# A row spread to all partitions: through a scratch row in DRAM and not by transposes on TensorE

## The chip, the core and the metric

One core of a Trainium2 chip runs the whole program. The metric is the device time of one execution in microseconds, over several runs. The profile is of one execution: TensorE is PE (its weight loads PEld), VectorE DVE, ScalarE ACT, GpSimd POOL, SyncE SP.

## The reference

A graph layer over 16 batches of 512 nodes with 256 features, a residual and a layer norm. Per batch, cut to what matters:

```python
Xw = X @ Wv + bv
sj = Xw @ aw[:d, 0]
si = Xw @ aw[d:, 0]
e = leaky_relu(sj[:, None, :] + si[:, :, None] + ab[0], negative_slope=0.2)
alpha = A * exp(e)
transition = alpha / (sum(alpha, axis=-1, keepdims=True) + 1e-12)
H, Xk = 0, X
for k in range(3):
    H = H + Xk @ Wk[k] + bk[k]
    Xk = transition @ Xk
x = layernorm(x + relu(H))
```

si is one number per node and sj another; e needs, for each pair of nodes, one of each.

## The kernel before

A batch's nodes are four tiles of 128. The kernel works with the transposed alpha (node j on the partitions, node i along the row), so that it can be the stationary operand of both hops. The number sj is then one per partition, which an instruction takes as a scalar operand, and si is a row of 512 that must stand in every partition.

Each fp32 product is made of three matmuls on a high and a low part (fp32r), so PE does, per batch: features B (x times Wk[0], with the columns for sj and si folded in, 4 tiles), features A (x times Wk[2] and Wk[1], 4 tiles), the transposes of x and adj, hop 1 and hop 2 (4 tiles each, 12 matmuls per tile).

The batches are pipelined by hand. In `iteration(b, n, m)`, with n = b + 1 and m = b + 2, every engine has a written order. PE (line 371): hop 1 of b, tiles 0 and 1; `spread_si(n)`; hop 1, tiles 2 and 3; features A of n, tile by tile, each of the first three with a turn of adj of n behind it; the turns of x of m; the last turn of adj; then hop 2 of b and features B of m in turns. Engines meet only through semaphores, and each engine's queue is served in order.

The path of si: features B leave si as column SI of `feat_ps`; DVE's `keep_xw0` (line 559) adds the bias and writes it to `xw0` in SBUF, one number per partition and tile. PE's `spread_si` (line 302) waits until all four tiles of that are there (`feat_out`) and transposes each column, broadcast to 128 columns, into a PSUM bank (`xt_ps`, for the first batch `hop_ps`): after that every partition holds the row. ACT's `slope_si` (line 447) multiplies it by 0.2 into `si_slope`, and DVE's `score` (line 574) takes si_slope, the scalar of sj, and the row itself from PSUM. ACT's `exponential` (452), DVE's `make_alpha` (584), ACT's `high_alpha` (457) and POOL's `low_alpha` (791) follow.

Around it stand, on ACT (line 477): `high_g1(b, 0)`, `slope_si(n)`, `high_g1(b, 1)`, exponential 0, `high_g1(b, 2)`, exponential 1, `high_g1(b, 3)`, `high_g2(n, 0)`, exponential 2, `high_g2(n, 1)` and on. On DVE: `leave_hop1(b, 0)`, `leave_hop1(b, 1)`, score 0, `leave_hop1(b, 2)`, score 1, `leave_hop1(b, 3)`, score 2, `low_g2(n, 0)`, score 3, alpha 0, `low_g2(n, 1)` and on. The features A have two PSUM banks, so PE's `features_a(n, 2)` (line 298) waits for `low_g2(n, 0)` and `features_a(n, 3)` for `low_g2(n, 1)`:

```python
pe.wait_ge(feat_out[t % 2], 4 * n.at + 2 + t // 2)
split_product(feat_ps[:, t % 2, 0:WA], 0, WA, n, t).then_inc(featA_done, 1)
```

SP issues all loads of x and adj and the stores of the result. `replace(n)` waits for the last turn of adj of batch n, loads the adj of n + 2, waits for the copy of x's residual and loads the x of n + 2; `store(b)` waits for the normalised batch b. In the loop `replace(b)` and `store(b - 2)` alternate.

Of the kernel before, what the change touches and what calls it, by code (L numbers as in the profile page):

```python
# [10 lines left out]
P = 128  # L31
# [29 lines left out]
def gnn_resnorm(nc, x, adj, Wv, bv, aw, ab, Wk, bk, out):  # L61
# [11 lines left out]
    with ExitStack() as ctx:  # L73
        def sb(name, shape, dt=F32):
            return ctx.enter_context(nc.sbuf_tensor(name, shape, dt))
# [4 lines left out]
        def sem(name):  # L80
            return ctx.enter_context(nc.semaphore(name))
# [34 lines left out]
        g2_low = sb("g2_low", [P, NT, D], F32R)  # L116
        si_slope = sb("si_slope", [P, N])
# [48 lines left out]
        featA_done = sem("featA_done")  # L166
        si_spread = sem("si_spread")
# [33 lines left out]

        x_d = x.rearrange("b (t p) d -> b p t d", p=P)
# [5 lines left out]
        def si_rows(n):  # L208

            return hop_ps[:, 1, :] if n is FIRST else xt_ps[:, 0, :]  # L210
# [11 lines left out]
        def _(sp):  # L222
# [3 lines left out]
            def load_a(n):  # L226
                sp.dma_start(a_in[:, n.slot], a_d[n.at]).then_inc(a_loaded[n.slot], 16)
# [9 lines left out]

            def store(b):
                sp.wait_ge(normalised, NT * (b.at + 1))
                sp.dma_start(out_d[b.at], y[:, b.slot]).then_inc(stored[b.slot], 16)  # L240
# [8 lines left out]
            load_a(batch(1))  # L249
            replace(batch(0))  # L250
            replace(batch(1))
            with sp.Fori(1, B // 2 - 1) as i:
                for ahead in range(2):
                    replace(in_loop(i, ahead))
                    store(in_loop(i, ahead - 2))
            for b in range(B - 4, B - 1):
                store(batch(b))
# [10 lines left out]
        def _(pe):  # L268
# [32 lines left out]

            def spread_si(n):


                pe.wait_ge(feat_out[0], 4 * n.at + 2)
                pe.wait_ge(feat_out[1], 4 * n.at + 2)
                for t in range(NT):
                    mm = pe.transpose(si_rows(n)[:, t * P:(t + 1) * P],  # L308
                                      xw0[:, n.slot, t, SI:SI + 1].to_broadcast([P, P]), ident[:, :])
                mm.then_inc(si_spread, 1)  # L310
# [60 lines left out]
            def iteration(b, n=None, m=None):  # L371
                hop1(b, 0)
                hop1(b, 1)
                if n:
                    spread_si(n)
# [31 lines left out]
            spread_si(FIRST)  # L407
# [26 lines left out]
        def _(act):  # L434
# [10 lines left out]
            def slope_si(n):  # L445
                act.wait_ge(si_spread, n.at + 1)
                act.mul(si_slope[:, :], si_rows(n), SLOPE).then_inc(si_sloped, 1)  # L447
# [429 lines left out]
```

## Time and profile before

| | us |
|---|---|
| median of 3 runs | 392.1 (390.06 to 393.7) |
| span of the profiled execution, first to last instruction | 391.4 |
| PE busy | 377.2 |
| DVE busy | 298.7 |
| ACT busy | 217.8 |
| POOL busy | 157.9 |

The profiled execution is known by its span alone; it lies 0.7 us under the median of the runs. Busy times are of instructions; a semaphore wait or the issue of a DMA is not counted as busy. The granted TensorE clock is a share of full speed: 1.0 is 2.4 GHz and 0.5 is 1.2 GHz; its mean over the span is 0.981. The chain that ended last is followed back from the last instruction, at each step to what released it.

### The profile page before, as it was taken

The numbers are of one execution on the slowest core, as the hardware profiler recorded it, in microseconds if no ns is written. First come the engines' busy times: TensorE is split into PE (matmuls) and PEld (weight loads), VectorE is DVE, ScalarE is ACT, GpSimd is POOL, SyncE is SP. The second block draws the span as 40 slices with busy tenths as digits, with TensorE's granted clock in tenths as the row PEclk, the third lists the DMA queues.
The fourth block names the chain that finished last, engine by engine and source line by source line (L and its number), as shares of the span: only waits on it lengthen the run. The fifth ranks groups of instructions, "written<-read, shape, count | busy, mean of one in ns | idle before, by whom it ended". The sixth has DMA issues, their size and how long they took to land.

```text
span 391.4 us, 7974 instructions
## 1 busy us (share of the span) xinstructions
PE 377.2 (96%) x2773; PEld 354.1 (90%) x2773; DVE 298.7 (76%) x763; ACT 217.8 (56%) x451; POOL 157.9 (40%) x203
## 2 busy tenths in 40 slices
PE   5799999999999999999999999999999999999993
PEld 4679899999989999998999999899999989999893
DVE  0767787877778778777887877788787778878785
ACT  2264817647384664738467373746737375673832
POOL 2314434445342454534245353424535352453512
PEclk9589999999999999999999999999999999999999
DMA  7604050512406051140604114060411506001013
GB/s 222 247 2 162 2 161 3 180 36 74 144 2 214 0 167 47 64 150 0 214 0 157 57 42 172 0 214 0 148 66 30 184 0 214 0 0 56 1 55 107
DMA packets 26846, 35.18 MB, mean 90 GB/s; under 512 B 1069, under 2 KB 18480, under 8 KB 26832
## 3 DMA queue, kind: packets, MB, share of 16 engines
q1 hardware_dynamic: 26192, 34.34, 25.9%
q10 hardware_dynamic: 560, 0.52, 0.6%
q0 software_dynamic: 80, 0.13, 0.2%
q8 instruction: 8, 0.13, 0.1%
q14 instruction: 6, 0.05, 0.0%
HBM read 26.61 MB, written 8.39 MB: 89 GB/s over the span
## 4 chain that ended last, share of the span: by engine, by line
PE 93%; DVE 4%; DMA 2%; ACT 0%; issue 0%; POOLq 0%; SPq 0%; DVEq 0%; POOL 0%
PE feat_ps L289 12%; PE feat_ps L291 12%; PE feat_ps L290 12%; PE hop_ps L333 8%; PE hop_ps L335 8%; PE hop_ps L334 8%; PE hop_ps L350 7%; PE hop_ps L354 7%; PE hop_ps L351 7%; PE adj_ps L317 7%; PE xt_ps L278 3%; DMA wv_sb<-in_L_gnn_Wv_dram 2%; PE xt_ps L308 2%; DVE scratch L722 1%; DVE dots L740 1%; DVE xt_low L554 0%
## 5 line engine op out<-in xcount | busy, mean ns | idle before, releaser
L791 POOL TENSOR_TENSOR alpha_low<-alpha,alpha_high 128x512 fp32r<-128x512 f32 x63 | 82.2, 1317 | 82.8 <-ACT alpha_high L457 82.8
L289 PE MATMUL feat_ps<-w_high,xt_high 128*128 128x260 f32 (+1 forms) x256 | 92.7, 362 | 3.0 <-DVE w_low L731 1.9
L291 PE MATMUL feat_ps<-w_high,xt_low 128*128 128x260 f32 (+1 forms) x256 | 88.0, 344 | 0.0
L290 PE MATMUL feat_ps<-w_low,xt_high 128*128 128x260 f32 (+1 forms) x256 | 87.8, 343 | 0.0
L463 ACT CAST g_high<-g 128x256 fp32r<-128x256 f32 x64 | 25.9, 405 | 93.5 <-DVE g L603 92.1
L333 PE MATMUL hop_ps<-g_high,alpha_high 128*128 128x258 f32 x256 | 73.9, 289 | 0.0
L335 PE MATMUL hop_ps<-g_high,alpha_low 128*128 128x258 f32 x256 | 72.6, 284 | 0.0
L334 PE MATMUL hop_ps<-g_low,alpha_high 128*128 128x256 f32 x256 | 72.0, 281 | 0.0
L350 PE MATMUL hop_ps<-g_high,alpha_high 128*128 128x256 f32 x248 | 70.5, 284 | 0.0
L354 PE MATMUL hop_ps<-g_low,alpha_high 128*128 128x256 f32 x248 | 69.1, 279 | 0.0
L351 PE MATMUL hop_ps<-g_high,alpha_low 128*128 128x256 f32 x248 | 69.0, 278 | 0.0
L786 POOL TENSOR_TENSOR g_low<-g,g_high 128x256 fp32r<-128x256 f32 x60 | 44.2, 739 | 34.5 <-ACT g_high L463 33.4
L289 PEld LDWEIGHTS feat_ps<-w_high,xt_high 128*128 128x128 f32 x256 | 49.5, 193 | 7.1 <-issue 2.8
L565 DVE TENSOR_TENSOR g_low<-feat_ps,g_high 128x256 fp32r<-128x256 f32 x64 | 27.2, 425 | 36.1 <-ACT xw L443 33.8
L291 PEld LDWEIGHTS feat_ps<-w_high,xt_low 128*128 128x128 f32 x256 | 49.3, 193 | 5.6
L452 ACT ACTIVATE expo<-expo,xw 128x512 f32<-128x512 f32 x64 | 46.5, 731 | 12.6 <-DVE expo L574 12.6
L290 PEld LDWEIGHTS feat_ps<-w_low,xt_high 128*128 128x128 f32 x256 | 49.7, 194 | 2.9
L457 ACT CAST alpha_high<-alpha 128x512 fp32r<-128x512 f32 x64 | 40.5, 633 | 15.3 <-DVE alpha L584 15.3
L334 PEld LDWEIGHTS hop_ps<-g_low,alpha_high 128*128 128x128 f32 x256 | 48.6, 190 | 0.0
L333 PEld LDWEIGHTS hop_ps<-g_high,alpha_high 128*128 128x128 f32 x256 | 48.3, 189 | 0.0
L335 PEld LDWEIGHTS hop_ps<-g_high,alpha_low 128*128 128x128 f32 x256 | 48.2, 188 | 0.0
L574 DVE SCALAR_TENSOR_TENSOR expo<-si_slope,xw,xt_ps 128x512 f32<-128x512 f32 x60 | 44.4, 740 | 3.9 <-ACT si_slope L447 3.9
(78 smaller groups left out, 686.9 us busy)
## 6 DMA issues: line engine op xcount, KB each, us to landing
a_in<-in_adj_dram SPq DMA_DIRECT2D x16, 1024.0 KB, 5.3
x_in<-in_x_dram SPq DMA_DIRECT2D x16, 512.0 KB, 3.6
out_dram<-y SPq DMA_DIRECT2D x15, 512.0 KB, 3.1
w_raw<-in_L_gnn_Wk_dram SPq DMA_DIRECT2D x2, 256.0 KB, 8.1
aw_row<-in_L_gnn_aw_dram ACTq DMA_DIRECT2D x1, 256.0 KB, 5.2
w_raw<-in_L_gnn_Wk_dram ACTq DMA_DIRECT2D x1, 256.0 KB, 6.9
wv_sb<-in_L_gnn_Wv_dram SPq DMA_DIRECT2D x1, 256.0 KB, 8.0
out_dram<-y SPq DMA_DIRECT2D x1, 256.0 KB, 2.2
```

The lines of the kernel that those rows point to most:

```text
L289: pe.matmul(ps, xh, w_high[:, dt, c0:c1], start=(dt == 0), stop=False)
L290: pe.matmul(ps, xh, w_low[:, dt, c0:c1], start=False, stop=False)
L291: mm = pe.matmul(ps, xl, w_high[:, dt, c0:c1], start=False, stop=(dt == DT - 1))
L333: pe.matmul(ps[:, 0:D + 2], ah, g2_high[:, j, :], start=(j == 0), stop=False)
L334: pe.matmul(ps[:, 0:D], ah, g2_low[:, j, :], start=False, stop=False)
L335: mm = pe.matmul(ps[:, 0:D + 2], al, g2_high[:, j, :], start=False, stop=(j == NT - 1))
L350: pe.matmul(ps, ah, g1_high[:, j, :], start=(j == 0), stop=False)
L351: pe.matmul(ps, al, g1_high[:, j, :], start=False, stop=False)
L354: mm = pe.matmul(ps, ah, g1_low[:, j, :], start=False, stop=(j == NT - 1))
L452: act.activation(expo[:, j, :], expo[:, j, :], ACT.Exp, bias=xw0[:, n.slot, j, SJ:SJ + 1]).then_inc(expo_done, 1)
L574: dve.scalar_tensor_tensor(out=expo[:, j, :], in0=si_slope[:, :], scalar=xw0[:, n.slot, j, SJ_REST:SJ_REST + 1], in1=si_rows(n), op0=ALU.a ...
L791: pool.tensor_tensor(alpha_low[:, n.slot, j, :], alpha[:, j, :], alpha_high[:, n.slot, j, :].bitcast(F32), ALU.subtract).then_inc(alpha_sp ...
```

## The change

PE no longer transposes si. SP issues two transfers per batch: the column of si from `xw0` (128 partitions, 4 tiles, single elements of 4 B) to a row of 512 in DRAM, and, once that has landed, that row broadcast to 128 partitions of `si_row` in SBUF, one slot for each of two batches. ACT's `slope_si` waits for the second transfer, and `slope_si` and `score` read `si_row`. SP's loop is written out, with `spread_si(b + 1)` behind `store(b - 2)`.

```diff
+        si_row = sb("si_row", [P, 2, N])
...
+        si_d = nc.dram_tensor("si_nodes", (2, N), F32, kind="Internal").ap()
...
-            return hop_ps[:, 1, :] if n is FIRST else xt_ps[:, 0, :]
+            return si_row[:, n.slot, :]
...
+            def spread_si(n):
+
+                sp.wait_ge(feat_out[0], 4 * n.at + 2)
+                sp.wait_ge(feat_out[1], 4 * n.at + 2)
+                after(sp, si_spread, 16 * (n.at - 1))
+                sp.dma_start(si_d[n.slot].rearrange("(t p) -> p t", p=P),
+                             xw0[:, n.slot, :, SI],
+                             allow_slow_non_contiguous=True).then_inc(si_written, 16)
+                sp.wait_ge(si_written, 16 * (n.at + 1))
+                sp.dma_start(si_row[:, n.slot, :], si_d[n.slot].partition_broadcast(P)).then_inc(si_spread, 16)
...
+            spread_si(FIRST)
             replace(batch(0))
+            spread_si(SECOND)
             replace(batch(1))
-            with sp.Fori(1, B // 2 - 1) as i:
-                for ahead in range(2):
-                    replace(in_loop(i, ahead))
-                    store(in_loop(i, ahead - 2))
-            for b in range(B - 4, B - 1):
+            spread_si(batch(2))
+            for b in range(2, B - 2):
+                replace(batch(b))
+                store(batch(b - 2))
+                spread_si(batch(b + 1))
+            store(batch(B - 4))
+            spread_si(LAST)
+            for b in range(B - 3, B - 1):
                 store(batch(b))
...
-            def spread_si(n):
-
-
-                pe.wait_ge(feat_out[0], 4 * n.at + 2)
-                pe.wait_ge(feat_out[1], 4 * n.at + 2)
-                for t in range(NT):
-                    mm = pe.transpose(si_rows(n)[:, t * P:(t + 1) * P],
-                                      xw0[:, n.slot, t, SI:SI + 1].to_broadcast([P, P]), ident[:, :])
-                mm.then_inc(si_spread, 1)
...
                 hop1(b, 0)
                 hop1(b, 1)
-                if n:
-                    spread_si(n)
                 hop1(b, 2)
                 hop1(b, 3)
...
                 features_b(FIRST, t)
-            spread_si(FIRST)
             pe.wait_ge(wa_split, 1)
...
-                act.wait_ge(si_spread, n.at + 1)
+                act.wait_ge(si_spread, 16 * (n.at + 1))
                 act.mul(si_slope[:, :], si_rows(n), SLOPE).then_inc(si_sloped, 1)
```

## Rows read from the trace of the kernel before

**Rows 1.** The page, its first lines and part 1: span, busy us by engine.

```profile
span 391.4 us, 7974 instructions
PE 377.2 (96%) x2773; PEld 354.1 (90%) x2773; DVE 298.7 (76%) x763; ACT 217.8 (56%) x451; POOL 157.9 (40%) x203
```

**Rows 2.** The page, part 4: the chain that ended last, by engine.

```profile
PE 93%; DVE 4%; DMA 2%; ACT 0%; issue 0%; POOLq 0%; SPq 0%; DVEq 0%; POOL 0%
```

**Rows 3.** That chain in order of time: start us, us, what.

```profile
20.62 1.09 PE hop_ps L308 x4
...
174.30 0.44 PE xt_ps L308 x4
...
197.23 0.44 PE xt_ps L308 x4
```

**Rows 4.** Timeline of DVE in one batch: start us, us, instruction [idle before].

```profile
172.26 0.43 DVE L559 TENSOR_TENSOR xw<-feat_ps,bias_row 128x260 f32<-128x260 f32 x1
...
179.74 0.42 DVE L565 TENSOR_TENSOR g_low<-feat_ps,g_high 128x256 fp32r<-128x256 f32 x1 [0.54 <-ACT xw L443]
...
181.56 0.42 DVE L565 TENSOR_TENSOR g_low<-feat_ps,g_high 128x256 fp32r<-128x256 f32 x1
```

**Rows 5.** Timeline of ACT in the same batch.

```profile
174.78 0.60 ACT L447 ACTIVATE si_slope<-xt_ps 128x512 f32<-128x512 f32 x1 [0.45 <-PE xt_ps L308]
...
178.58 0.41 ACT L463 CAST g_high<-g 128x256 fp32r<-128x256 f32 x1
179.06 0.37 ACT L442 CAST g_high<-feat_ps 128x256 fp32r<-128x256 f32 x1
...
187.64 0.62 ACT L457 CAST alpha_high<-alpha 128x512 fp32r<-128x512 f32 x1 [0.95 <-DVE alpha L584]
...
189.13 2.07 ACT L468 ACTIVATE y<-y,shift,inv_std 128x256 f32<-128x256 f32 x4
```

**Rows 6.** Timeline of PE in the same batch: the third and fourth tile of features A.

```profile
181.04 0.48 PE L289 MATMUL feat_ps<-w_high,xt_high 128*128 128x512 f32 x1
...
182.87 0.48 PE L289 MATMUL feat_ps<-w_high,xt_high 128*128 128x512 f32 x1
```

**Rows 7.** Timeline of SP in the same batch.

```profile
191.36 0.40 SPq L240 DMA_DIRECT2D out_dram<-y  x1
```

**Rows 8.** DMA issues of the whole program: count, KB each, median us to landing.

```profile
a_in<-in_adj_dram SPq DMA_DIRECT2D x16, 1024.0 KB, 5.3
x_in<-in_x_dram SPq DMA_DIRECT2D x16, 512.0 KB, 3.6
out_dram<-y SPq DMA_DIRECT2D x15, 512.0 KB, 3.1
...
aw_row<-in_L_gnn_aw_dram ACTq DMA_DIRECT2D x1, 256.0 KB, 5.2
...
out_dram<-y SPq DMA_DIRECT2D x2, 128.0 KB, 1.8
```

**Rows 9.** Timeline of DVE at the start.

```profile
20.05 0.43 DVE L559 TENSOR_TENSOR xw<-feat_ps,bias_row 128x260 f32<-128x260 f32 x1 [0.87 <-PE feat_ps L291]
...
23.91 0.42 DVE L565 TENSOR_TENSOR g_low<-feat_ps,g_high 128x256 fp32r<-128x256 f32 x1
```

**Rows 10.** Timeline of ACT at the start.

```profile
21.75 0.60 ACT L447 ACTIVATE si_slope<-hop_ps 128x512 f32<-128x512 f32 x1 [7.40 <-PE hop_ps L308]
```

**Rows 11.** Timeline of PE at the start, up to the first batch's third tile.

```profile
7.28 1.22 PE L278 MATMUL xt_ps<-ident,x_in 128*128 128x128 f32 x8 [2.91 <-DMA x_in<-in_x_dram]
...
17.05 0.58 PE L289 MATMUL feat_ps<-w_high,xt_high 128*128 128x260 f32 x1 [0.79 <-DVE xw L559]
...
24.76 0.48 PE L289 MATMUL feat_ps<-w_high,xt_high 128*128 128x512 f32 x1
```

**Rows 12.** Stretches of 1 us: busy by engine, granted clock (PEclk), DMA share, GB/s.

```profile
8.00:9.00 1.00, 0.97 (x5) 0.63 (x4) 0.00 (x0) 1.00 (x3) 0.00 (x0) 0.55 0.94 307
...
21.00:22.00 1.00, 1.00 (x6) 0.96 (x5) 0.00 (x0) 0.25 (x1) 0.00 (x0) 0.62 0.00 0
```

More of the change, by code:

```diff
@@ L166, in gnn_resnorm @@
         featA_done = sem("featA_done")
+        si_written = sem("si_written")
         si_spread = sem("si_spread")
```

## The prediction

> **What bounds the kernel now.** I read the page's busy shares first, then the chain of work that ended last, then that chain in order of time, and then one batch of the middle engine by engine. TensorE (PE) is busy for 96% of the span [rows 1] and 93% of the chain that set the end is PE's own instructions [rows 2]: apart from the start, PE waits for nobody. In order of time the chain repeats every 22.93 us (197.23 - 174.30), and in each period there is one piece of 0.44 us, the four transposes of line 308 that spread si; the first batch's copy of it costs 1.09 us [rows 3]. These pieces lie on the path, so taking them away can give at most 15 x 0.44 + 1.09 = 7.7 us. Everything else depends on when si now arrives.
>
> **What waits for si.** I follow batch n's si in the iteration of batch b = n - 1. The last of the four additions into xw0 (line 559) ends at 172.26 + 0.43 = 172.69 [rows 4]. The transposes follow, and ScalarE (ACT) starts si_slope at 174.78 [rows 5]. Behind si_slope, ACT has in its queue the casts of g1 for tiles 1 to 3, two exponentials and then the copies of features A's tile 0; it leaves g1's tile 3 at 178.58 + 0.41 = 178.99 and makes g2_high from 179.06 [rows 5]. VectorE (DVE) has, behind three scores and two more exits of hop 1, g2_low of tile 0 from 179.74 to 180.16 [rows 4]. From the start of si_slope to the end of g2_low that is 5.38 us, and ACT's queue stands tight over it: g1's tile 3 ends 0.07 us before g2_high begins, so nothing in between can be squeezed out. PE's features_a(n, 2) overwrites the bank that g2_low reads, so it waits for g2_low; in the kernel before it starts at 181.04 [rows 6]. The cover is thus 181.04 - 180.16 = 0.88 us, less about 0.05 for the signal, 0.83 us. The rest of hop 1, features A's tiles 0 and 1 and two turns of adj need nothing that stands behind si, so PE runs up to that place and stops there.
>
> **The change, part by part.** Removed: 0.44 us of PE per batch for 15 batches, 1.09 us in the first. ACT's si_slope and DVE's scores read SBUF and no longer PSUM: I cost that at nothing, because the cast from SBUF of the same shape (0.62 us) and si_slope from PSUM (0.60 us) [rows 5] lie 0.02 us apart, and both engines have waits that would take it up.
>
> Added: SP waits for the same 172.69, issues a store of 512 separate elements of 4 B to DRAM, waits until it has landed, issues a broadcast load of 256 KB, and ACT waits for that. On SP's queue the pair stands behind batch b's two loads and the store of an earlier batch. One period later that store is issued at 191.36 [rows 7], so here at 168.43; such stores land 3.1 us later [rows 8], at 171.53, and nothing of it is in the way at 172.69. Behind the pair stands only the next batch's load of adj, which waits for the turns of adj at the end of features A. An SP wait costs 0.16 us: ACT's normalisation ends at 189.13 + 2.07 = 191.20 [rows 5] and SP's store follows at 191.36 [rows 7].
>
> The two landings are the unknown. Store: 128 KB in 128 pieces lands after 1.8 us, 512 KB in 512 pieces after 3.1 [rows 8], so a piece of 1 KB adds 1.3 / 384 = 0.0034 us and the fixed part is about 1.4. If a piece of 4 B cost nothing, the store would take 1.4; it is not shown that any lands below 1.8, so 1.8 is the lower end. If such a piece cost twice a 1 KB piece, 1.4 + 512 x 0.0068 = 4.9 is the upper end. I take 3.1, the row with as many pieces. Load: 512 KB lands after 3.6 us and 1024 KB after 5.3 [rows 8], so 256 KB would by the same line take 3.6 - 0.85 = 2.75; that is my value. Lower end 1.8 again, upper end 5.2, the time of the broadcast of aw, of the same size and shape, though in the rush of the start [rows 8].
>
> The Trainium skill ("DMA: Bandwidth & Descriptors", section "Anatomy of one DMA — SWDGE (gpsimd) path") gives a fit, for DMAs that GpSimd issues, of about 2.0 us fixed and the bytes at 436 GB/s. It would make the store 2.0 and the load 2.6, 1.25 us less than my pair, and the whole about 445 us by an estimate. Its "Rules for kernel authors" say that a strided last dimension lowers to one descriptor per element, which speaks against such a store; no row here shows one.
>
> si_slope can then start at 172.69 + 0.16 + 3.1 + 0.16 + 2.75 + 0.05 = 178.91, 4.13 us later than before. Of these 0.83 are covered, so features_a(n, 2) starts 3.30 us later than before, and since PE would now reach it 0.44 us sooner, PE stands still there for 3.74 us. After it the order repeats with the same distances: DVE's g2_low of tile 1 starts 181.56 - 179.74 = 1.82 us after that of tile 0 [rows 4] and PE comes to its next wait 182.87 - 181.04 = 1.83 us later [rows 6], so the later waits bring nothing more, and nothing gives it back, as PE was full to begin with. 15 x 3.30 = 49.5 us.
>
> First batch: the addition ends at 20.05 + 0.43 = 20.48 [rows 9]; si_slope moves from 21.75 [rows 10] to 20.48 + 6.22 = 26.70. g2_low of tile 0 comes after two scores only; it ends at 23.91 + 0.42 = 24.33, so 2.58 us lie in between [rows 9, 10], or about 2.46 without the wait for PE that is in it. So features_a(0, 2) moves from 24.76 [rows 11] to 26.70 + 2.46 + 0.05 = 29.21: 4.4 us.
>
> Clock: PE stood still for 2.91 us before 7.28 [rows 11], and the granted clock fell from 2.4 to 1.2 GHz about 8.1 (0.55 in 8 to 9, [rows 12]), 0.8 us after the work had resumed. It rose at about 21.8 (0.62 in 21 to 22 [rows 12]), after 4.7 us of almost unbroken work from 17.05 [rows 11]. The new stall is longer than that gap. Its price lies between nothing (the clock stays) and half of 4.7 = 2.35 us per stall (it falls each time and rises no sooner). I take 1.2, half of it, for 16 stalls: 19 us. No row shows a gap of such length in steady work, so this is the weakest term.
>
> Sum: the profiled span of 391.4 + 49.5 + 4.4 + 19 = 464.3 us. The span is 0.7 us under the median of the runs shown (392.1); with that the forecast is 465 us.
>
> **Rivals.**
> 1. The stall comes, and the clock stays: a gap in steady work is not one after a cold start. 465 - 19 = 446 us. For it: PE is full on both sides of the gap.
> 2. The clock falls at every stall for the full 4.7 us: 16 x 2.35 = 38 in place of 19, 484 us. For it: a gap of 2.91 us did it. The Trainium skill ("TensorE: Matmul & The Clock Gate", "HAM oscillation") describes a loop in which each wait for a DMA has the next burst of matmuls start at 1.2 GHz, every time. The one gap of the trace agrees with it.
> 3. Small pieces are slow, or 128 readers of one row are: with 4.9 or with 5.2 in place of my value, some 2 us more per batch, 16 x 2 = 32 more: 497 us, and 515 with rival 2's clock. Against it: no row of 4 B pieces stands alone.
> 4. Both transfers are near the shortest landing of the trace: 1.8 + 1.8 is 2.25 us less, 16 x 2.25 = 36 less, and the gap of 1.5 us leaves the clock alone: 446 - 36 = 410 us.
> 5. Other side: the round trip hides, and PE keeps its 0.44 us: 392.1 - 7.7 = 384 us. si_slope may be 0.83 us late, or 0.39 with the transposes gone if PE is not to wait at all. That needs store and load together within 2.55 us for no loss (5.85 - 3.30 = 2.55) and 2.1 for the full gain. The shortest single landing of the trace is 1.8 [rows 8], so two in series need 3.6. Nothing speaks for it.
>
> **How the numbers follow.** My forecast of 465 has a chance of 0.35; the clock stays (446) 0.23; it falls each time (484) 0.2; slow pieces (497 to 515) 0.11; short landings (410 to 425) 0.08; hidden 0.03. Leaving out hidden, most of the short landings and half of the slow ones gives 425 to 505. A measurement of this kernel can tell about 1% from no change. Faster by over 1% is 0.02 (of the hidden case), within 1% is 0.02 (0.01 of the hidden case and 0.01 of the short landings, where the round trip only just turns), and slower 0.96.
>
> **What would show it.** Right: the period between two passes of the same line grows from 22.9 to about 26 us or more; PE has one gap of 3 to 4 us per batch, ahead of line 289's third tile, put down to DVE's g2_low (line 565); ACT's si_slope waits for a DMA; SP shows a store and a load per batch, landing in about 3.1 and 2.75 us. The clock term: stretches of granted clock 0.5 after the gaps, mean below 0.98. Wrong: PE without gaps; a gap at another place, such as the adjacency's turns or hop 2; landings outside 1.8 to 5.2; a store of y or a load of the next batch still under way when the pair is issued, so that the pair waits in the DMA queue.

## The result and the profile after

The changed kernel takes 601.6 us (median of 4 runs, 600.2 to 602.4) against 391.5 us for the kernel before on the same chip: a ratio of 1.537, 95% interval 1.531 to 1.543. The forecast of 465 us and its range of 425 to 505 lie far below it.

The page of the kernel after: its first line, then the chain that ended last, by engine and by line.

```profile
span 600.6 us, 7753 instructions
...
PE 40%; DMA 39%; DVE 13%; ACT 4%; issue 3%; POOL 0%; DVEq 0%; POOLq 0%; SPq 0%
DMA si_nodes<-xw 26%; DMA si_row<-si_nodes 12%; PE feat_ps L288 7%; PE feat_ps L289 6%; PE feat_ps L290 6%; PE hop_ps L340 5%; PE hop_ps L339 5%; PE hop_ps L343 5%; DVE expo L560 3%; PE adj_ps L306 3%; PE xt_ps L277 2%; DVE g L589 2%; ACT si_slope L433 2%; DVE h L602 1%; DVE y L612 1%
```

The span has grown by 209 us, and PE's share of the chain has fallen from 93% [rows 2] to 40%. The two new transfers now hold 38% of it, the store twice as much as the load.

The chain in order of time, one batch (start us, us, what):

```profile
263.58 0.44 DVE xw L545
264.07 9.05 DMA si_nodes<-xw
...
273.14 5.14 DMA si_row<-si_nodes
278.30 0.64 ACT si_slope L433
...
283.12 0.44 DVE g_low L551
283.61 0.80 PE feat_ps L288
```

This is the chain that the prediction followed: the addition, the store, the load, si_slope, g_low of tile 0, the third tile of features A. Only two of its pieces have another size. The store's 9.05 us and the load's 5.14 us stand where 3.1 and 2.75 were put in. The whole program agrees (queue, count, KB, median us from issue to landing):

```profile
out_dram<-y SPq DMA_DIRECT2D x15, 512.0 KB, 3.1
si_row<-si_nodes SPq DMA_DIRECT2D x16, 256.0 KB, 5.0
...
si_nodes<-xw SPq DMA_DIRECT2D x16, 2.0 KB, 9.1
```

The store of y beside it, with 256 times the bytes, lands after 3.1 us as before [rows 8]. PE stands at the forecast place in every batch. The waits of the whole program (us in total, times, longest) and PE's timeline (idle before in brackets):

```profile
PE feat_ps L288 <- DVE g_low L551: 182.6, 16, 14.0
```

```profile
247.11 0.79 PE L288 MATMUL feat_ps<-w_high,xt_high 128*128 128x512 f32 x1 [11.55 <-DVE g_low L551]
...
283.61 0.80 PE L288 MATMUL feat_ps<-w_high,xt_high 128*128 128x512 f32 x1 [11.45 <-DVE g_low L551]
...
287.04 0.78 PE L288 MATMUL feat_ps<-w_high,xt_high 128*128 128x512 f32 x1
```

After the stall a matmul takes 0.80 us and not 0.48 [rows 6], and the fourth tile comes 287.04 - 283.61 = 3.43 us after the third, not 1.83: half clock. Stretches of the kernel after (us, then busy of PE, PEld, DVE, ACT, POOL, then granted clock, DMA share, GB/s) show when it fell, when it rose, and what the store did:

```profile
251.00:252.00 1.00, 1.00 (x4) 0.71 (x4) 0.77 (x2) 0.24 (x1) 0.69 (x1) 0.50 0.00 0
252.00:253.00 1.00, 1.00 (x7) 0.82 (x6) 0.00 (x0) 0.10 (x1) 0.60 (x1) 0.98 0.00 0
...
265.00:265.25 0.25, 0.25 (x5) 0.25 (x4) 0.20 (x1) 0.01 (x1) 0.25 (x1) 1.00 0.84 7
...
265.50:273.00 7.50, 6.66 (x46) 5.79 (x44) 0.81 (x3) 0.14 (x1) 1.27 (x4) 1.00 0.00 0
273.00:276.25 3.25, 0.00 (x0) 0.00 (x0) 0.00 (x0) 0.00 (x0) 0.00 (x0) 0.95 0.00 0
276.25:278.00 1.75, 0.00 (x0) 0.00 (x0) 0.00 (x0) 0.00 (x0) 0.00 (x0) 0.50 0.38 150
```

The clock falls from 2.4 to 1.2 GHz near the end of the stretch 273.00 to 276.25, while PE stands still, and the work after a stall runs at 0.50; after the stall that ends at 247.11 it is back up by the stretch that begins at 252. The store's packets are done by 265.5: the DMA engines were busy for 84% of the quarter of a microsecond from 265.00, and hardly outside it. Then nothing moves for 7.5 us, and the load is issued at 273.14. Its first data move at about 276.25, 3.1 us later.

**Where the time went.** SP's timeline, one pass of the store's line and the same 13 batches later:

```profile
82.71 0.37 SPq L226 DMA_DIRECT2D si_nodes<-xw  x1
...
551.71 0.36 SPq L226 DMA_DIRECT2D si_nodes<-xw  x1
```

That is 551.71 - 82.71 = 469.0 us, 36.08 a batch against 22.93 before [rows 3]: 13.15 more. In the batch shown it is 283.61 - 264.02 = 19.59 from the end of the addition to features A's third tile, against 181.04 - 172.69 = 8.35 before [rows 4, 6]: 11.24 of the 13.15. The other 1.9 is the half clock, as far as these rows show. In the first batch the third tile starts at 34.91 and not at 24.76 [rows 11]: 10.2. Sum: 15 x 13.15 + 10.2 = 207, of the 209.

### The profile page after: what moved, and what is told of

It is laid out like the page before. It is cut to its first block, busy times and chain, and to the rows that moved or that the text cites. A ratio compares the mean times of both kernels' runs of the same rounds, so it can differ in the third digit from the quotient of the medians.

```text
span 600.6 us, 7753 instructions
## 1 busy us (share of the span) xinstructions
PE 406.5 (68%) x2709; PEld 372.2 (62%) x2709; DVE 294.7 (49%) x763; ACT 216.5 (36%) x451; POOL 162.5 (27%) x203
## 4 chain that ended last, share of the span: by engine, by line
PE 40%; DMA 39%; DVE 13%; ACT 4%; issue 3%; POOL 0%; DVEq 0%; POOLq 0%; SPq 0%
DMA si_nodes<-xw 26%; DMA si_row<-si_nodes 12%; PE feat_ps L288 7%; PE feat_ps L289 6%; PE feat_ps L290 6%; PE hop_ps L340 5%; PE hop_ps L339 5%; PE hop_ps L343 5%; DVE expo L560 3%; PE adj_ps L306 3%; PE xt_ps L277 2%; DVE g L589 2%; ACT si_slope L433 2%; DVE h L602 1%; DVE y L612 1%
## 5 line engine op out<-in xcount | busy, mean ns | idle before, releaser
L288 PE MATMUL feat_ps<-w_high,xt_high 128*128 128x260 f32 (+1 forms) x256 | 105.2, 411 | 183.2 <-DVE g_low L551 182.6
L288 PEld LDWEIGHTS feat_ps<-w_high,xt_high 128*128 128x128 f32 x256 | 55.7, 217 | 192.1 <-DVE g_low L551 186.4
L560 DVE SCALAR_TENSOR_TENSOR expo<-si_slope,xw,si_row 128x512 f32<-128x512 f32 x64 | 47.5, 745 | 200.9 <-ACT si_slope L433 200.9
L772 POOL TENSOR_TENSOR g_low<-g,g_high 128x256 fp32r<-128x256 f32 x60 | 48.7, 812 | 210.1 <-ACT g_high L449 209.0
L289 PE MATMUL feat_ps<-w_low,xt_high 128*128 128x260 f32 (+1 forms) x256 | 97.8, 382 | 0.0
L290 PE MATMUL feat_ps<-w_high,xt_low 128*128 128x260 f32 (+1 forms) x256 | 97.5, 381 | 0.0
L433 ACT ACTIVATE si_slope<-si_row 128x512 f32<-128x512 f32 x16 | 10.1, 629 | 206.1 <-DMA si_row<-si_nodes 206.1
L322 PE MATMUL hop_ps<-g_high,alpha_high 128*128 128x258 f32 x256 | 72.6, 284 | 0.0
L290 PEld LDWEIGHTS feat_ps<-w_high,xt_low 128*128 128x128 f32 x256 | 55.4, 216 | 8.0
L289 PEld LDWEIGHTS feat_ps<-w_low,xt_high 128*128 128x128 f32 x256 | 56.4, 220 | 4.2
```

The costliest lines, as they stand in the source:

```text
L288: pe.matmul(ps, xh, w_high[:, dt, c0:c1], start=(dt == 0), stop=False)
L289: pe.matmul(ps, xh, w_low[:, dt, c0:c1], start=False, stop=False)
L290: mm = pe.matmul(ps, xl, w_high[:, dt, c0:c1], start=False, stop=(dt == DT - 1))
L322: pe.matmul(ps[:, 0:D + 2], ah, g2_high[:, j, :], start=(j == 0), stop=False)
L560: dve.scalar_tensor_tensor(out=expo[:, j, :], in0=si_slope[:, :], scalar=xw0[:, n.slot, j, SJ_REST:SJ_REST + 1], in1=si_rows(n), op0=ALU.a ...
L772: pool.tensor_tensor(g1_low[:, t, :], g1[:, t, :], g1_high[:, t, :].bitcast(F32), ALU.subtract).then_inc(g1_split, 1)
```

## The experiments

**Two theories of the slow landings.** One is traffic: the new transfers land late because of what moves beside them, and they disturb the others. The other is the form: a store of single elements, or a broadcast of one row, is slow by itself. The first kernel is the kernel before, with unused transfers of several shapes issued by SP, which alone waits for them.

```diff
+            def probe(kind):
+                column = probe_col[:, :, SI]
+                if kind == "row":
+                    d = sp.dma_start(row_d.rearrange("(t p) -> p t", p=P), column, **slow)
+                elif kind == "apart64":
+                    d = sp.dma_start(a64_d.rearrange("(t p) e -> p t e", p=P)[:, :, 0], column, **slow)
...
+                d.then_inc(probed[kind], 16)
+                sp.wait_ge(probed[kind], 16 * probe_count[kind])
...
                 replace(batch(b))
                 store(batch(b - 2))
+                for kind in PLAN[b - 2]:
+                    probe(kind)
```

> The kernel before, si still spread by PE. SP adds, behind each store of y, two or three transfers that nobody uses, each waited for by SP alone: the store of 512 single elements of 4 B as the change makes it (row_dram), the same 512 elements each to a line of 64 B (apart64_dram) or 512 B (apart512_dram) of its own, to SBUF (probe_turn), 128 pieces of 16 B (packed_dram), 4 pieces of 512 B (lines_dram), one piece of 2 KB (line_dram); and loads of 256 KB: the broadcast of the row just written (L284), of a row of adj that nobody writes (L286), and 128 different rows (L288). Theory A, small writes that share lines of DRAM are confirmed late: row 7 to 11 us, apart 2 to 3, SBUF 2, packed 3 to 5, lines and line 2. Theory B, single elements are slow wherever they go: row, apart and SBUF all 7 to 11, packed and lines 2. Theory C, any small write to DRAM is late: all stores to DRAM 7 or more, SBUF 2. Loads: theory D, reading one row 128 times is slow: both broadcasts 5, different rows 2.75; theory E, only a fresh row is slow: the first broadcast 5, the other two 2.75. The time itself: 391 in all theories, since nobody waits; if the traffic hurts, 395 or more.

Measured: 392.3 us, ratio 1.0024 (1.0000 to 1.0048). The transfers cost the kernel 0.5% at most. SP's timeline shows a row store, and the next issue, which waits for its landing; below it, from the list of DMA issues, the store of the same 512 elements with a line of its own for each.

```profile
76.51 0.50 SPq L263 DMA_DIRECT2D row_dram<-probe_col  x1
88.07 0.33 SPq L277 DMA_DIRECT2D probe_in<-row_dram  x1
```

```profile
apart_dram<-probe_col SPq DMA_DIRECT2D x4, 2.0 KB, 3.1
```

The row store took 88.07 - 76.51 = 11.6 us here, and 8.6 and 11.0 in its other two copies. The same number of elements set 64 or 512 B apart landed after 2.9 to 3.6. The same elements into SBUF landed after 2.8 to 3.2, and 2 KB in larger pieces after 1.1 to 3.7. Traffic falls as the main cause, and so does the single element as such: what is slow is the row, where its elements stand close together. Of the loads, the broadcast of an old row of adj landed after 3.0 to 3.4, 128 different rows after 2.5 to 2.6, and the row just written after 3.1 and 4.1. The first transfer of each group stood directly behind the store of y, so its time still holds some of that store's tail.

**Is it the arrival that costs, or something else of the change?** If the round trip alone is to blame, a kernel with the same transfers whose ACT does not need them at once must lose nearly nothing. ACT waits for the row of the batch before and uses that (the result is thus of the wrong row).

```diff
-            return si_row[:, n.slot, :]
+            return si_row[:, 0 if n is FIRST else 1 - n.slot, :]
...
-                act.wait_ge(si_spread, 16 * (n.at + 1))
+                act.wait_ge(si_spread, 16 if n is FIRST else 16 * n.at)
```

> The changed kernel, but ACT's si_slope waits for the broadcast of the batch before and uses that batch's row (the first batch its own), so each round trip has a whole batch of time. Values of si are thus those of another batch. Theory, the loss is the latency alone: PE has no stall after the first batch and keeps its 0.44 us, 391.5 - 6.6 + 11 to 14 for the first batch's stall = 396 to 399. Rival, the traffic, SP's waits or the reads of SBUF in place of PSUM cost something in steady work: a period above 22.5 us, 405 or more.

Measured: 398.8 us, ratio 1.0215 (1.0190 to 1.0241), inside what the theory gave. SP's timeline has two batches 226.24 - 203.75 = 22.49 us apart, 0.44 less than before: PE's four transposes are gone and nothing takes their place. The waits of the whole program show the one stall left, that of the first batch.

```profile
203.75 0.37 SPq L226 DMA_DIRECT2D si_nodes<-xw  x1
...
226.24 0.37 SPq L226 DMA_DIRECT2D si_nodes<-xw  x1
```

```profile
PE feat_ps L288 <- DVE g_low L551: 12.8, 1, 12.8
```

So the lateness of si is the whole loss of the loop, and the transposes' 0.44 us a batch are a real gain. It is over the kernel before all the same, as the first batch, which has no earlier row to use, pays 12.8 us and 15 x 0.44 = 6.6 come back.

**Which of the two transfers.** The store is left out, and the broadcast reads a row of adj, which is old data (the row is then not si).

```diff
-                sp.dma_start(si_d[n.slot].rearrange("(t p) -> p t", p=P),
-                             xw0[:, n.slot, :, SI],
-                             allow_slow_non_contiguous=True).then_inc(si_written, 16)
-                sp.wait_ge(si_written, 16 * (n.at + 1))
-                sp.dma_start(si_row[:, n.slot, :], si_d[n.slot].partition_broadcast(P)).then_inc(si_spread, 16)
+                sp.dma_start(si_row[:, n.slot, :], adj[3, 5].partition_broadcast(P)).then_inc(si_spread, 16)
```

> The changed kernel without the store: SP issues the broadcast at the same place, from a row of adj, so si is not what it should be. Theory D, a broadcast of one row lands after 5.0 us whatever row it is: si_slope starts 172.69 + 0.16 + 5.0 + 0.05 = 177.90, 3.1 us later than before, 2.3 us per batch over the cover, 15 x 2.3 + 3.4 = 38 and 429 us with the clock at 2.4 GHz, 467 if each stall of 2.7 us costs 2.35 more. Theory E, only a fresh row is slow, 2.75 us: about 393.

Measured: 395.8 us, ratio 1.0116 (1.0080 to 1.0151). The DMA issues and the waits:

```profile
si_row<-in_adj_dram SPq DMA_DIRECT2D x16, 256.0 KB, 3.1
```

```profile
PE feat_ps L284 <- DVE g_low L547: 6.6, 13, 2.3
```

128 readers of one row land after 3.1 us; it is only a row just written that takes 5.0. And a single trip of 3.1 us nearly hides: PE waits 2.3 us in the first batch and (6.6 - 2.3) / 12 = 0.36 in each of the 12 others. The prediction's chain gives 172.69 + 0.16 + 3.1 + 0.05 = 176.00 for si_slope, 1.22 late, which would have left a stall of 1.22 - 0.83 + 0.44 = 0.83. The cover was thus estimated some 0.5 us too small.

**The clock's part.** The kernel after, with 100 transposes of the identity on PE ahead of the third tile of features A, into a bank that is free there, so that PE does not stand still.

```diff
+            def keep_warm(transposes):
+                for _ in range(transposes):
+                    pe.transpose(xt_ps[:, 0, 0:P], ident[:, :], ident[:, :])
...
+                        if t == 2:
+                            keep_warm(100)
```

> The changed kernel with 100 transposes of the identity on PE, written to a PSUM bank that is free there, in front of features A's third tile: 100 x 0.109 = 10.9 us of work that nobody needs inside a stall of 11.45. Theory, the half clock after the stall costs 2.35 us per batch: the clock stays at 1.0, the period falls from 36.8 to about 34.5 and the time from 601 to 564 to 568. Rival, what comes after the stall is held by DVE and ACT and not by the clock: 601 again.

Measured: 562.2 us, ratio 1.438 (1.4355 to 1.4405), mean clock 0.979 against 0.832. PE's timeline after the filler has the full clock: the fourth tile stands 1.84 us behind the third, as before [rows 6].

```profile
232.93 0.50 PE L288 MATMUL feat_ps<-w_high,xt_high 128*128 128x512 f32 x1
...
234.77 0.48 PE L288 MATMUL feat_ps<-w_high,xt_high 128*128 128x512 f32 x1
```

SP's next store, on its timeline:

```profile
247.58 0.37 SPq L226 DMA_DIRECT2D si_nodes<-xw  x1
```

The period is (515.12 - 80.22) / 13 = 33.45 us, 2.63 less than that of the kernel after. Not all of that is the clock: the landings were shorter here too (8.3 and 4.7 in the medians; from store to si_slope 13.10 us in the mean over 16 batches, against 14.16), and the filler ran on for some 0.5 us after g_low was there in most batches. The way from features A's third tile to the next store holds neither. It is 247.58 - 232.93 = 14.65 us here (14.6 to 14.7 in the other batches of the loop), and 22.93 - 8.35 = 14.58 to the end of the addition in the kernel before. In the kernel after it is 264.07 - 247.11 = 16.96 in one batch, 16.0 to 17.5 in the others, and 16.6 in the mean. The half clock thus costs 2.0 us a batch, close to the 1.9 above: some 30 us of the 210.

**What makes the row store slow.** Four theories remained: elements that share a line of 64 B wait for one another; or a line of 512 B; or it is writes of different DMA engines into one line; or any piece under 512 B is slow. The second probe is again the kernel before with unused transfers, now behind the landed store of y. Beside the row (16 elements in 64 B) it stores 512 elements 8, 16 and 32 B apart, and a row in which each partition's four elements stand side by side (`pmajor`).

```diff
+         gap_d = {k: nc.dram_tensor(f"{k}_dram", (N, e), F32, kind="Internal").ap()
+                  for k, e in (("gapa", 2), ("gapb", 4), ("gapc", 8))}
...
+                elif kind == "gapa":
+                    d = sp.dma_start(gap_d[kind].rearrange("(t p) e -> p t e", p=P)[:, :, 0], column, **slow)
+                elif kind == "pmajor":
+                    d = sp.dma_start(pmajor_d.rearrange("(p t) -> p t", p=P), column, **slow)
```

> The kernel before with unused transfers behind the landed store of y, as in the first probe. Stores of 512 elements of 4 B: in a row (L265 here), 8 B apart (gapa), 16 B apart (gapb), 32 B apart (gapc), in a row but with each partition's four elements side by side (pmajor); 128 pieces of 16 B (packed), 4 of 512 B (lines), each followed by the broadcast of what was just written; twice the row's store is followed by a broadcast of another row and only then by its own. Theory, the writes that share a line of 64 B are done one after another: row (16 in a line) 8.5 to 11.5 us, gapa 5 to 6, gapb 3 to 4, gapc 2 to 3; pmajor as long as row, or, if only writes of different DMA engines get in each other's way, 2 to 3. packed 1.5 to 3, lines 1.2. The broadcast directly behind the row's store 3 to 5, its sum with the store about 14; behind another load 3.0, since the writes are then over; behind packed and lines 3.0. Rival, a line is 512 B: gapa, gapb and gapc as long as row.

Measured (one run): 391.0 us. From SP's timeline a row store, and the load issued on its landing:

```profile
78.61 0.37 SPq L261 DMA_DIRECT2D row_dram<-probe_col  x1
86.56 0.33 SPq L275 DMA_DIRECT2D probe_in<-row_dram  x1
```

The other stores, from the list of DMA issues (medians):

```profile
gapa_dram<-probe_col SPq DMA_DIRECT2D x2, 2.0 KB, 3.8
...
gapc_dram<-probe_col SPq DMA_DIRECT2D x2, 2.0 KB, 2.1
packed_dram<-probe_packed SPq DMA_DIRECT2D x2, 2.0 KB, 1.4
...
gapb_dram<-probe_col SPq DMA_DIRECT2D x2, 2.0 KB, 2.7
...
pmajor_dram<-probe_col SPq DMA_DIRECT2D x2, 2.0 KB, 7.2
```

The row took 86.56 - 78.61 = 7.95 us (8.07, 8.20 and 8.24 in its other copies). With 16, 8, 4 and 2 elements in 64 B the landing is 8.1, 3.8, 2.7 and 2.1 us: it falls with each doubling of the distance. The price by pieces falls, as all have 512 of them. So does a line of 512 B that is slow however many elements stand in it, as 16 or more stand in each at all of these spacings; a line of 512 B whose elements wait for one another in turn does not fall, as its count is halved with each step too. `pmajor` stays at 7.2, so the order is not the main matter; who sends is left open, as no row shows which DMA engine serves which partition. Packed into 128 pieces of 16 B the same 2 KB land after 1.4.

**How wide the line is.** A third probe of the same kind sets the elements four to 64 B, side by side in one half of it or 16 B apart, two to 64 B likewise, and one to 64 or 128 B; here each partition's four elements are neighbours.

```diff
+                if kind == "two_close":
+                    d = sp.dma_start(probe_d[kind].rearrange("p (a e) -> p a e", e=16)[:, :, 0:2],
+                                     column.rearrange("p (a b) -> p a b", b=2), **slow)
+                else:
+                    d = sp.dma_start(probe_d[kind].rearrange("p (a e) -> p a e", e=STEP[kind])[:, 0:NT, 0],
+                                     column, **slow)
```

> The kernel before, with unused stores on SP's queue behind the landed store of y, as in the second probe. The second probe left open whether the line in which 4 B elements wait for one another is of 64 or of 32 B: 2 elements in 64 B landed after 2.1 us, and an element with 64 B of its own after 1.9 in another kernel, which is too near to tell. Here the same 512 elements stand four in 64 B side by side (all in one half of 32 B) or 16 B apart (two in each half), two in 64 B side by side (one half) or 32 B apart (one in each half), and one in 64 or 128 B. Line of 64 B: the close and the spread arrangement land alike, four after about 2.7 us, two after 2.1, one in 64 B after 1.9 to 2.0. Line of 32 B: the close ones are slower, four close as eight in 64 B were, 3.8, against 2.7 spread; two close 2.7 against 2.1 spread; one in 64 B as two spread, 2.1. Line of 128 B: one in 64 B slower than one in 128 B by some 0.2 us. The kernel's own time stays at about 391 us.

Measured (one run): 391.7 us. The list of DMA issues (medians):

```profile
two_spread_dram<-probe_col SPq DMA_DIRECT2D x5, 2.0 KB, 3.1
four_close_dram<-probe_col SPq DMA_DIRECT2D x4, 2.0 KB, 2.9
four_spread_dram<-probe_col SPq DMA_DIRECT2D x4, 2.0 KB, 3.4
two_close_dram<-probe_col SPq DMA_DIRECT2D x4, 2.0 KB, 3.1
```

Close is no slower than spread, 2.9 against 3.4 and 3.1 against 3.1, so a line of 32 B falls. But 64 B isn't borne out either: one element to 64 B took 2.4 to 2.7 us in four copies, one to 128 B 2.0 to 2.1 in three, and two to 64 B take 3.1 here where they took 2.1 in the row's order. This arrangement has a price of its own, up to 1 us, that the count in a line doesn't explain. Four neighbours 4 B apart are not slow by themselves, either (2.9); what stands is that many 4 B elements crowded into a stretch of DRAM are. How wide that stretch is stays open: each wider spacing also spreads the whole store, from 2 KB in the row to 32 KB at 64 B, so these runs do not tell elements that share a line from a store that covers a short range.

**The spacing alone, in the changed kernel.** Each element gets 64 B of its own; the load, which would have to pick them out again, reads a row of adj in their place (the row is not si).

```diff
-        si_d = nc.dram_tensor("si_nodes", (2, N), F32, kind="Internal").ap()
+        si_d = nc.dram_tensor("si_nodes", (2, N, 16), F32, kind="Internal").ap()
...
-                sp.dma_start(si_d[n.slot].rearrange("(t p) -> p t", p=P),
+                sp.dma_start(si_d[n.slot].rearrange("(t p) e -> p t e", p=P)[:, :, 0],
...
-                sp.dma_start(si_row[:, n.slot, :], si_d[n.slot].partition_broadcast(P)).then_inc(si_spread, 16)
+                sp.dma_start(si_row[:, n.slot, :], adj[3, 5].partition_broadcast(P)).then_inc(si_spread, 16)
```

> The changed kernel with one address changed: each of the 512 elements goes to a line of 64 B of its own. Since they then form no row, the broadcast behind it reads a row of adj, so si is not what it should be; the waits and the number and size of the pieces are those of the changed kernel. Theory, the writes that share a line make the loss: store 2.0, load 3.1, so si_slope starts 0.06 + 2.0 + 0.16 + 3.1 + 0.05 = 5.4 us after the last addition, 3.3 us later than in the kernel before, 2.4 over the cover: 391 + 15 x 2.4 + 2 = 429 us with the clock up, up to 460 with 1.9 us of half clock per stall. Rival, 512 single elements are slow in this place wherever they go: store 8 or more, 500 us or more.

Measured: 442.7 us, ratio 1.1321 (1.1277 to 1.1365), mean clock 0.960. The DMA issues and the waits:

```profile
si_row<-in_adj_dram SPq DMA_DIRECT2D x16, 256.0 KB, 3.1
...
si_nodes<-xw SPq DMA_DIRECT2D x16, 2.0 KB, 1.9
```

```profile
PE feat_ps L288 <- DVE g_low L551: 38.0, 16, 4.4
```

As many elements, as many pieces, the same place in the queue: 1.9 us in place of 9.1, and 159 us off the time, the load's 1.9 us a batch among them. Behind the first batch's 4.4, PE waits (38.0 - 4.4) / 15 = 2.2 us a batch, where the prediction's chain with 1.9 and 3.1 put in gives 3.74 - 0.85 = 2.9.

**A row that can be read back.** GpSimd first gathers each partition's four numbers, the store writes 128 pieces of 16 B, and ACT and DVE read the row out of order, with a stride of 16 B.

```diff
-            return si_row[:, n.slot, :]
+            return si_row[:, n.slot, :].rearrange("p (q t) -> p t q", t=NT)
...
-                sp.dma_start(si_d[n.slot].rearrange("(t p) -> p t", p=P),
-                             xw0[:, n.slot, :, SI],
-                             allow_slow_non_contiguous=True).then_inc(si_written, 16)
+                sp.wait_ge(si_packed, n.at + 1)
+                sp.dma_start(si_d[n.slot].rearrange("(p t) -> p t", p=P),
+                             si_col[:, n.slot, :]).then_inc(si_written, 16)
...
-                act.mul(si_slope[:, :], si_rows(n), SLOPE).then_inc(si_sloped, 1)
+                act.mul(si_slope[:, :].rearrange("p (t q) -> p t q", t=NT), si_rows(n), SLOPE).then_inc(si_sloped, 1)
...
+                pool.tensor_tensor(si_col[:, n.slot, :], xw0[:, n.slot, :, SI], zeros[:, :],
+                                   ALU.add).then_inc(si_packed, 1)
```

> The changed kernel, but POOL first gathers the four numbers of each partition side by side (one operation of 0.2 us on 128 x 4), SP stores 128 pieces of 16 B, and the row has another order, which ACT and DVE read with a stride of 16 B. Theory, single elements that share lines make the loss: store 2.0, load 3.1, si_slope 0.25 + 0.16 + 2.0 + 0.16 + 3.1 + 0.05 after the addition, 3.6 us later than in the kernel before, 2.8 over the cover: 391 + 42 + 2 = 435 us with the clock up, 465 with some 1.9 us of half clock per stall. Rival, any write to DRAM and reading it back is that slow: 600. If DVE's reads with a stride take twice as long (score 740 to 1300 ns), 15 x 2 us more.

Measured: 489.0 us, ratio 1.248 (1.2436 to 1.2521). The DMA issues, then the groups by line (busy us, mean ns, idle before and what ended it):

```profile
si_row<-si_nodes SPq DMA_DIRECT2D x16, 256.0 KB, 4.0
...
si_nodes<-si_col SPq DMA_DIRECT2D x16, 2.0 KB, 1.4
```

```profile
L560 DVE SCALAR_TENSOR_TENSOR expo<-si_slope,xw,si_row 128x512 f32<-128x512 f32 x64 | 74.1, 1160 | 75.2 <-ACT si_slope L433 75.2
...
L433 ACT ACTIVATE si_slope<-si_row 128x512 f32<-128x512 f32 x16 | 17.9, 1122 | 75.2 <-DMA si_row<-si_nodes 75.2
```

The landings come to 1.4 + 4.0, near the 2.0 + 3.1 of the expectation. But the strided reads take a score from 745 ns in the kernel after to 1160 and si_slope from 629 to 1122, and both stand on the chain between the row and g_low. It is the case with the dearer reads of the expectation, and the order within the row has to be put right somewhere else.

**Early enough.** What is left is to ask for the row earlier than features B can give it. si is also x times one vector, Wv times the half of aw that belongs to si. From batch 2 on DVE forms it from x by four product-sums, one batch ahead; the packed store and the broadcast follow, and ACT makes a plain copy and si_slope at the end of the batch. PE has no transposes in the loop.

```diff
+            def dot_si(m, t):
+                dve.tensor_tensor_reduce(products[:, t, :], x_in[:, m.slot, t, :], wsi_row[:, :],
+                                         1.0, 0.0, ALU.mult, ALU.add,
+                                         si_col[:, m.slot, t:t + 1]).then_inc(si_dotted, 1)
...
+            def slope_ahead(m):
+                act.wait_ge(si_landed, 16 * (m.at - 1))
+                row = si_row[:, m.slot, :].rearrange("p (q t) -> p t q", t=NT)
+                act.copy(si_flat[:, :].rearrange("p (t q) -> p t q", t=NT), row)
+                act.mul(si_slope[:, :].rearrange("p (t q) -> p t q", t=NT), row, SLOPE).then_inc(si_sloped, 1)
```

> The kernel before, with si worked out one batch earlier: from batch 2 on DVE forms it directly from x (four products with a row of weights and sums, some 0.35 us each, put where DVE waited), SP sends 128 pieces of 16 B to DRAM and broadcasts them back while PE is in features A, and ACT makes si_slope and a plain copy of the row in its idle time at the end of the batch. PE has no transposes of si from batch 2 on. Theory, the round trip is free when it has a batch of time: period 22.93 - 0.44 = 22.5, 391.4 - 14 x 0.44 + 0.5 = 386 us. Rival, DVE's 1.4 us or ACT's 1.2 us push g2_low past PE: 391 or more, with PE waiting for g2_low.

Measured: 394.2 us, ratio 1.0065 (1.0043 to 1.0087): the stall is gone, and it is still a little slower. DVE's timeline, and PE's waits:

```profile
174.83 0.41 DVE L623 CUSTOM_DVE_ANT_0 products<-x_in,wsi_row 128x256 f32<-128x256 f32 x1
...
176.17 0.97 DVE L623 CUSTOM_DVE_ANT_0 products<-x_in,wsi_row 128x256 f32<-128x256 f32 x1
...
177.07 1.22 DVE L613 SCALAR_TENSOR_TENSOR expo<-si_slope,xw,si_flat 128x512 f32<-128x512 f32 x1
...
184.51 1.46 DVE L623 CUSTOM_DVE_ANT_0 products<-x_in,wsi_row 128x256 f32<-128x256 f32 x1
```

```profile
PE feat_ps L313 <- DVE g_low L604: 4.9, 12, 0.6
```

The same product takes 0.41, 0.97 and 1.46 us, and a score from SBUF 1.22. Both have two operands in SBUF, and POOL's timeline shows what runs beside them:

```profile
176.12 1.62 POOL L842 TENSOR_TENSOR g_low<-g,g_high 128x256 fp32r<-128x256 f32 x2 [0.22 <-issue]
```

The product of 176.17 and the score of 177.07 both start while this pair of instructions is under way. DVE then delivers g_low late, and PE waits up to 0.6 us in 12 batches.

**The same, with the plain copy in PSUM.** ACT writes the row's copy into the bank that the transposes used before, so that a score reads one operand from PSUM again, and the second product moves behind the third exit of hop 1.

```diff
-            return si_flat[:, :]
+            return xt_ps[:, 0, :]
...
-                act.copy(si_flat[:, :].rearrange("p (t q) -> p t q", t=NT), row)
+                act.wait_ge(xt_split, DT * (m.at + 1))
+                act.copy(xt_ps[:, 0, :].rearrange("p (t q) -> p t q", t=NT), row)
...
-                    dot_si(m, 1)
...
+                    dot_si(m, 1)
```

> The kernel e7_ahead, with two things moved so that DVE's operands don't both come from SBUF while POOL works: ACT writes the plain copy of the row to the free PSUM bank, where the score read it before, and the second of DVE's four products stands behind the third exit of hop 1, where POOL pauses. Theory, e7_ahead lost its 0.44 us per batch to products of 0.97 to 1.46 us in place of 0.41 and to a first score of 1.22 in place of 0.74, all beside POOL's work: now products near 0.45 and scores 0.74, period 22.5 us, 386 us. Rival, DVE is too full for four more operations wherever they stand: 391 to 394 as before.

Measured: 386.6 us against 390.6, ratio 0.9883 (0.9844 to 0.9923): 1.2% faster than the kernel before. The scores among the groups by line:

```profile
L613 DVE SCALAR_TENSOR_TENSOR expo<-si_slope,xw,xt_ps 128x512 f32<-128x512 f32 x60 | 44.3, 738 | 0.0
```

The scores are back at 738 ns. The products still take 824 in the mean, not the 0.4 of an undisturbed one, but where they stand now PE does not wait for them: SP's stores of the row stand 227.22 - 204.74 = 22.48 us apart, the period of the kernel whose row came early enough for nothing.

## Why the prediction was wrong

**The step that failed** is the sentence "I take 3.1, the row with as many pieces", with its upper end of 4.9 for the store: the store's landing was 9.1 us. Rival 3 had thought of it, but its price was bounded by the number of pieces ("if such a piece cost twice a 1 KB piece"), and the number is not what counts. The rows that it was read from are stores of y: their pieces are of 1 KB, and none has small ones side by side. The load was put at 2.75 with an upper end of 5.2, and it measured 5.0: inside its bounds, at the wrong end. A broadcast of old data is 3.1, close to the value taken.

With the right two sizes the prediction's own sum comes near. From the store's issue to si_slope it had 3.1 + 0.16 + 2.75 + 0.05 = 6.06 us, and 14.16 was measured: 8.1 more, 16 x 8.1 = 130 over the 465, which is 595. With the clock at 2.0 in place of 1.2, 16 x 0.8 = 13 more, it is 608 for a measured 601.6.

Point by point:

- *PE bounds the kernel, and the transposes are on its path, 0.44 us each*: right. Both kernels in which the row comes in good time have a period 0.45 us shorter.
- *PE stops at features A's third tile, on g_low of tile 0, once per batch, and the later waits bring nothing more*: right, 16 stalls there, and every other wait of PE for DVE or ACT in the program is 0.3 us or less.
- *A cover of 0.83 us*: too small by some 0.5 us, by the kernel without a store, and by 0.7 by the one with the spaced store. The next point is part of it.
- *0.16 us for each of SP's two waits*: too much, 264.07 - 264.02 = 0.05 and 273.14 - 273.12 = 0.02 in the batch shown.
- *Reads from SBUF in place of PSUM cost nothing*: right for the kernel after, 745 ns for a score and 629 for si_slope against 740 and 600; the early kernel shows that this depends on what GpSimd does beside it.
- *Nothing of other transfers in the way*: right. The probes beside the kernel before changed nothing, and the store's own packets were through by 265.5.
- *The clock, 1.2 us per stall*: too small. It falls at every stall, as rival 2 had it, and costs 1.9 to 2.0, somewhat less than the 2.35 of rival 2. The Trainium skill ("TensorE: Matmul & The Clock Gate", "HAM oscillation") has each wait for a DMA followed by a burst at 1.2 GHz; the trace agrees, with 0.79 or 0.80 us for the first matmul behind each of the 16 stalls. The one gap of the kernel before, which the prediction took to agree too, was not quite of that kind: there the clock fell only 0.8 us after the work had resumed.
- *First batch 4.4 us*: 10.2. The longer landings alone would make it 4.4 + 8.3 = 12.7, but the addition came sooner in this profile: the store behind it was issued at 18.12, and in the kernel before the addition ended at 20.48 [rows 9].
- *Rivals 4 and 5, short or hidden landings*: ruled out by the store alone.

That the crowding of the elements makes the store slow is shown, by the probe and by the changed kernel in which the spacing of the store was changed (9.1 us became 1.9). Why crowded elements hold one another up, and within what range, is not shown.

## What to carry to other kernels

A DMA's landing is not priced by its bytes or its pieces alone: for a store of single elements, ask how close they stand in the destination (8.1 us at 4 B in a probe, 1.9 at 64 B in the changed kernel), and gather them in SBUF first where they are neighbours (1.4). Before a short operation on the path is replaced by a round trip through DRAM, measure from the consumer backwards how late the operand may come (here about 1 us, where the packed store and its load took 1.4 + 4.0 in series); if it does not fit, look for an earlier source of the same number, as x was for si. And a transfer may be priced in the old kernel before anything is rebuilt: issued there unused, with only its own queue waiting for it, it tells its landing at no cost to the time.

## What the hardware showed that was not expected

- **Small writes side by side.** 512 elements of 4 B land after 8.1 us when they stand 4 B apart, 3.8 at 8 B, 2.7 at 16, 2.1 at 32, and 1.9 at 64 (this one in the changed kernel), in the row's order. In the kernel after nearly all of the data moved in a quarter of a microsecond (265.00 to 265.25); from 265.5 to the landing at 273.12 nothing moved. The Trainium skill ("DMA: Bandwidth & Descriptors", "Anatomy of one DMA — SWDGE (gpsimd) path") has, for DMAs that GpSimd issues, a fixed cost of about 2.0 us that is mostly the wait for the write to be confirmed, and says of it: "This can cause a surprisingly long delay especially when the write target is HBM." For these stores of SP's the trace agrees with the place of the wait, and with the 2.0 where the elements stand 64 B apart (1.9); side by side 9.1 was measured, and 1.4 for the same bytes packed.
- **A row read just after it was written** lands later than another one: 5.0 us in the kernel after and 4.6 and 4.9 in the second probe directly behind its store, against 3.1 and 3.2 once another load had come in between, 3.8 for a row written in pieces of 16 B, 3.0 for one in pieces of 512 B, and 3.1 for old data. In the kernel after, a store that landed sooner had a slower load behind it (9.0 and 5.1 to 5.3, 11.4 and 3.1 to 3.2), and the two together took 13 to 15 us each time. So the store's semaphore seems to come before the row can be read at full speed. Why that is so, and why the store takes 9.1 us there and 8.1 in the probe, is open.
- **DVE with two operands in SBUF beside GpSimd**: 0.41 us became 0.97 to 1.46, and a score went from 0.74 to 1.22. The Trainium skill ("SBUF — State Buffer", "Who interferes with whom") names this pair: a DVE instruction with two SBUF inputs against a GpSimd one that reads SBUF, where whichever comes second waits. The trace agrees in the times: in the last kernel the 14 products with no GpSimd instruction beside them took 0.41 to 0.42 us, and the other 42 took 0.96 in the mean. It agrees in the cure too: with one operand in PSUM a score was back at 738 ns.
- **Reads of single fp32 numbers 16 B apart** cost DVE 1160 ns for 745, and ACT 1122 for 629.
